# Two heads in one output tile, an earlier turn of the rows, and a cross query split on GpSimd alone

**Trace summary.** The page is one execution under the profiler, slowest core; times in us unless marked ns, Lnnn a source line. Parts: engine busy times, 40 slices in busy tenths (PEclk is TensorE's granted clock), DMA queues, the critical chain, the costliest instruction groups (busy, mean ns, idle before and its releaser), DMA issues.

```text
span 622.3 us, 11786 instructions
## 1 busy us (share of the span) xinstructions
PE 553.3 (89%) x4161; PEld 311.7 (50%) x4161; DVE 455.5 (73%) x1290; ACT 371.9 (60%) x682; POOL 126.1 (20%) x296
## 2 busy tenths in 40 slices
PE   4975887878888999999999999997999999999994
PEld 3753665656565455444545445464444444444441
DVE  2979776567667987878878888776558677776754
ACT  2542876667678788888888888885242242243220
POOL 1553133343334422202112020220010000000000
PEclk9986999789799999999999999999999999999998
DMA  8888868786532215152442508500431522513410
GB/s 188 202 191 176 204 147 184 178 182 162 151 68 66 48 32 113 41 115 58 85 94 47 116 18 135 128 11 6 171 108 57 183 71 77 163 53 106 152 35 17
DMA packets 45228, 67.43 MB, mean 108 GB/s; under 512 B 6450, under 2 KB 32218, under 8 KB 42458
## 3 DMA queue, kind: packets, MB, share of 16 engines
q1 hardware_dynamic: 42898, 62.55, 41.6%
q0 software_dynamic: 1280, 3.67, 2.0%
q10 hardware_dynamic: 992, 0.46, 0.3%
HBM read 55.39 MB, written 11.27 MB: 107 GB/s over the span
## 4 chain that ended last, share of the span: by engine, by line
PE 40%; issue 29%; ACT 12%; DMA 9%; DVE 6%; POOL 3%; SPq 0%; POOLq 0%; DVEq 0%; ACTq 0%
PE banks L774 12%; PE banks L755 8%; ACT q_region L1080 8%; PE banks L738 7%; DMA qc_d<-qc_parts 6%; PE banks L790 2%; ACT p_region L1069 2%; DMA qks_d<-kc_region 2%; ACT o_t L1075 1%; PE banks L800 1%; PE banks L784 1%; PE banks L758 1%; PE banks L812 1%; DMA kc_region<-in_ctx 1%; PE banks L795 1%
## 5 line engine op out<-in xcount | busy, mean ns | idle before, releaser
L1069 ACT ACTIVATE p_region<-banks 128x512 f32<-128x512 f32 (+1 forms) x384 | 193.2, 565 | 42.7 <-PE banks L758 21.0
L1243 DVE TENSOR_REDUCE row_max<-banks 128x1 f32<-128x512 f32 x256 | 160.5, 682 | 26.8 <-PE banks L738 22.7
L1238 DVE CUSTOM_DVE_ANT_0 banks<-banks,mask_qk 128x256 f32<-128x256 f32 (+1 forms) x256 | 84.8, 385 | 39.9 <-PE banks L738 37.5
L755 PE MATMUL banks<-q_region,kc_region 128*128 128x256 bf16 x512 | 96.8, 272 | 5.2 <-ACT p_region L1069 4.3
L1136 ACT ACTIVATE kc_region<-banks 128x512 f32<-128x512 f32 x64 | 38.2, 597 | 103.7 <-PE banks L967 103.6
L738 PE MATMUL banks<-kc_region,q_region 96*128 96x512 bf16 x256 | 97.4, 381 | 0.7 <-DVE row_max L1243 0.7
L1080 ACT CAST q_region<-banks 32x1024 bf16<-32x1024 f32 x64 | 64.3, 1004 | 25.0 <-PE banks L784 24.1
L1424 DVE TENSOR_TENSOR kc_region<-kc_region,banks 128x512 f32<-128x512 f32 x64 | 43.9, 687 | 43.5 <-PE banks L970 31.8
L755 PEld LDWEIGHTS banks<-q_region,kc_region 128*128 128x128 bf16 x512 | 48.3, 98 | 41.4 <-ACT p_region L1069 13.1
L774 PE MATMUL banks<-p_region,v_cross 128*9 128x256 f32 x1024 | 67.5, 382 | 0.0
L955 PE MATMUL banks<-kc_region,ks_region 128*128 128x512 f32 x128 | 65.3, 593 | 0.0
(11 more groups left out here) (149 smaller groups left out, 768.7 us busy)
## 6 DMA issues: line engine op xcount, KB each, us to landing
kc_region<-wt_d SPq DMA_DIRECT2D x128, 128.0 KB, 2.9
kc_region<-kc_d SPq DMA_DIRECT2D x24, 384.0 KB
q_region<-qks_d SPq DMA_DIRECT2D x72, 64.0 KB
ks_region<-qks_d SPq DMA_DIRECT2D x24, 192.0 KB
q_region<-qc_d SPq DMA_DIRECT2D x72, 64.0 KB
qks_d<-kc_region SPq DMA_DIRECT2D x16, 192.0 KB, 5.7
kc_d<-prep_region SPq DMA_DIRECT2D x8, 384.0 KB, 8.6
kc_region<-in_k_plain SPq DMA_DIRECT2D x3, 896.0 KB
```

The costliest lines, as they stand in the source:

```text
L755: mm = nc.tensor.matmul(bank[:, at:at + qs], k_stack[:, n, h, kt * P:(kt + 1) * P], q_stack[:, n, h, 0:qs], start=True, stop=not k.masked)
L1069: nc.scalar.activation(probs[k.name][:, g % 2, h % G, at:at + size], pass2_bank(x, fill)[:, 0:size], ACT.Exp).then_inc(s.p_ready, 1)
L1238: red = nc.vector.tensor_tensor_reduce(out=scores, in0=scores, in1=mask_qk[:].rearrange("p n k -> p (n k)")[:, 0:keys], scale=-1.0, scalar ...
L1243: red = nc.vector.tensor_reduce(row_max[:, j, h:h + 1], pass1_bank(x, fill)[:, at:at + keys], AX_X, ALU.max, negate=True)
```

**Starting point.**

| stretch of the span (us) | PE busy | DVE busy | ACT busy | POOL busy | granted clock | DMA share |
|---|---|---|---|---|---|---|
| 62 to 105 (self) | 36.83 of 43 | 32.81 | 34.86 | 11.43 | 0.97 | 0.79 |
| 105 to 150 (self) | 35.84 of 45 | 27.97 | 30.34 | 16.46 | 0.89 | 0.77 |
| 150 to 195 (self) | 36.97 of 45 | 29.34 | 33.54 | 19.22 | 0.92 | 0.42 |
| 254 to 420 (cross) | 160.49 of 166 | 135.66 | 140.29 | 28.86 | 1.00 | 0.37 |

**Reference program.**

```python
x = layernorm(x + self_attn(x, W_qkv, W_out))            # causal, -slope[h] * distance
x = layernorm(x + cross_attn(x, ctx, Wq, bq, Wk, bk, Wv, bv, Wo, bo))
# router: softmax over 40 experts, top 6 of score + bias, weights x 2.5;
# experts 32..39 pass x through
x = layernorm(x + sum_e w_e * (silu(x Wg_e) * (x Wu_e)) Wd_e + x * sum(w_32..39))
```

**Patch.** Heads h and h+8 share one output tile of 18 rows. The values of each pair lie as `[v_h, 1, 0 x 9, v_h+8, 1]`, and a slice of 18 gives either head with nine zeros for the other. All four groups accumulate into one PSUM bank, which ScalarE copies once per item (512 columns) in place of four times (256 columns); four output turns of 128x128 stand in place of eight, and the division is done in one step. The finish moves: normalised rows on GpSimd from t=10 to t=8, their turn from 14 to 12, the cross query from 15 to 14. GpSimd makes all three parts of the cross query, where ScalarE made the first, and the wait for the store before moves from the normalised rows to the split. In the preparation the copies of the values are done in two halves, and GpSimd also fills the zeros; `xn_t` shares `att_t`, and two of the key parts lie in another region.

```diff
-        v_self = sb("v_self", [P, B, NQT, H, VW])
-        v_cross = sb("v_cross", [P, B, NCT, H, VW])
+        v_self = sb("v_self", [P, B, NQT, HALF, VPAIR])
+        v_cross = sb("v_cross", [P, B, NCT, HALF, VPAIR])
...
-            nc.gpsimd.memset(v_self[:, :, :, :, HD:VW], 1.0).then_inc(ones_made, 1)
-            nc.gpsimd.memset(v_cross[:, :, :, :, HD:VW], 1.0).then_inc(ones_made, 1)
-            nc.gpsimd.memset(zeros[:], 0.0).then_inc(const_made, 1)
+            for v in (v_self, v_cross):
+                nc.gpsimd.memset(v[:, :, :, :, HD:VW], 1.0)
+                nc.gpsimd.memset(v[:, :, :, :, VPAIR - 1:VPAIR], 1.0)
+                nc.gpsimd.memset(v[:, :, :, :, VW:2 * VW], 0.0).then_inc(ones_made, 1)
...  (norm_rows)
                 if x.kind.masked:
                     after(pool, s.x_turned, f)
-                    after(pool, s.qc_stored, 16 * f)
...  (split_query)
+                after(pool, s.qc_stored, 16 * f)
                 pool.wait_ge(s.qc_ready, f + 2)
+                nc.gpsimd.tensor_copy(qc_parts[:, 0], qc[:]).then_inc(s.qc_step, 1)
+                pool.wait_ge(s.qc_step, f * 3 + 1)
                 nc.gpsimd.tensor_tensor(qc_rest[:], qc[:], qc_parts[:, 0], ALU.subtract).then_inc(s.qc_step, 1)
-                nc.gpsimd.tensor_tensor(qc_parts[:, 1], qc_rest[:], zeros[:], ALU.add).then_inc(s.qc_step, 1)
+                nc.gpsimd.tensor_copy(qc_parts[:, 1], qc_rest[:]).then_inc(s.qc_step, 1)
...  (GpSimd's batch)
                     if x and h % G == G - 1:
                         split_max(x, h // G)
                     if fin:
-                        if t == 10:
+                        if t == 8:
                             norm_rows(fin)
-                        elif t == 11:
+                        elif t == 9:
                             store_rows(fin)
-                        elif t == 15 and fin.kind.masked:
+                        elif t == 14 and fin.kind.masked:
                             split_query(fin)
...  (p_at_v)
-                    after(pe, s.ot_ready, b * NG + g)
+                    if g == 0:
+                        after(pe, s.ot_ready, b)
...
-                        mm = nc.tensor.matmul(pv_bank[32 * i:32 * i + VW, 0:qs], values[:, b, kt, G * g + i],
+                        mm = nc.tensor.matmul(pv_bank[32 * i:32 * i + 2 * VW, m * S:m * S + qs],
+                                              values[:, b, kt, G * m + i, VW * late:VW * late + 2 * VW],
                                               probs[k.name][:, g % 2, i, at:at + qs],
-                                              start=(c == 0), stop=(c == k.nkt - 1))
+                                              start=(c == 0 and g == 0), stop=(c == k.nkt - 1 and g == NG - 1))
...  (turn_outputs, one call at t=3 in place of two at t=3 and t=4)
-                for g in range(NG):
-                    mm = nc.tensor.transpose(misc[:, g * P:(g + 1) * P], o_t[:, g, j * P:(j + 1) * P], ident[:])
+                for j in range(NQT):
+                    for m in range(NG // 2):
+                        mm = nc.tensor.transpose(misc[:, (2 * j + m) * P:(2 * j + m + 1) * P],
+                                                 o_t[:, m, j * P:(j + 1) * P], ident[:])
...  (shared_bank)
+                elif t == 12 and fin and fin.kind.masked:
+                    pe.wait_ge(max_put, now.maxima_put(3))
+                    turn_x(fin)
                 elif t == 13 and nxt:
-                    pe.wait_ge(max_put, now.maxima_put(3))
+                    if fin and fin.kind.masked:
+                        pe.wait_ge(s.xt_ready, fin.b + 1)
+                    else:
+                        pe.wait_ge(max_put, now.maxima_put(3))
                     turn_max(nxt, 0)
                 elif t == 14 and fin and fin.kind.masked:
+                    pe.wait_ge(s.xt_ready, fin.b + 1)
                     pe.wait_ge(max_put, nxt.maxima_put(0))
-                    turn_x(fin)
-                elif t == 15 and fin and fin.kind.masked:
-                    pe.wait_ge(s.xt_ready, fin.b + 1)
                     cross_q(fin)
...  (copy_outputs, ScalarE)
-                act.wait_ge(s.pv_full, x.b * NG + (g + 1))
-                nc.scalar.copy(o_t[:, g], pv_bank[:, 0:S]).then_inc(s.ot_ready, 1)
+                if g == NG - 1:
+                    act.wait_ge(s.pv_full, x.b * NG + NG)
+                    nc.scalar.copy(o_t[:].rearrange("p m q -> p (m q)"), pv_bank).then_inc(s.ot_ready, 1)
...  (copy_cross_q, ScalarE)
-                nc.scalar.activation(qc_parts[:, 0], misc[:, 0:S], ACT.Identity, bias=bq_col[:], scale=SCALE)
+                after(act, sems["self"].qc_split, x.b)
                 nc.scalar.activation(qc[:], misc[:, 0:S], ACT.Identity, bias=bq_col[:], scale=SCALE)\
                     .then_inc(sems["self"].qc_ready, 1)
...  (finish_step, VectorE)
                 if t == 3:
-                    normalise(x, 0)
-                elif t == 4:
-                    normalise(x, 1)
+                    normalise(x)
                 elif t == 7:
                     add_rows(x)
                 elif t == 8:
                     dve.wait_ge(s.y_added, f + 1)
                     gather_stats(ln_stats, ln_sum, NQT, chain)
-                elif t == 9:
                     mean_and_variance(ln_mv, ln_stats, NQT, Chain(dve, s.ln_step, f + 1), s.var_ready)
```

More of the change, by code:

```diff
@@ L34 @@
 VW = HD + 1
+HALF = H // 2
+VPAIR = 3 * VW
 PARTS = 3
@@ L61 @@
 N_STACK = TERMS + PARTS
-N_CONST = 6
+N_CONST = 3
 PADE = 32
@@ L180, in __call__ @@
                 return self.region[:, self.at - n:self.at]
-        prep_region = sb("prep_region", [P, 6144])
+        prep_region = sb("prep_region", [P, (B - 2) * PARTS * SC // 2])
         prep, prep_early, prep_kc = Carve(prep_region), Carve(p_region), Carve(kc_region)
@@ L193, in decoder_layer @@
         qk_parts = [prep_kc(PARTS * S).bitcast(BF16).rearrange("p (a t) -> p a t", a=PARTS) for _ in range(PART_BUFS)]
-        kc_parts = [prep(PARTS * SC // 2).bitcast(BF16).rearrange("p (a t) -> p a t", a=PARTS) for _ in range(B)]
+        kc_parts = [carve(PARTS * SC // 2).bitcast(BF16).rearrange("p (a t) -> p a t", a=PARTS)
+                    for carve in (B - 2) * (prep,) + 2 * (prep_kc,)]
         assert prep_early.at <= 2 * G * (CROSS.width - SELF.width)
@@ L229, in decoder_layer @@
         neg_max = sb("neg_max", [P, NQT, P], BF16)
-        o_t = sb("o_t", [P, NG, S])
-        sum_inv = sb("sum_inv", [P, NQT, H])
+        o_t = sb("o_t", [P, NG // 2, S])
+        sum_inv = sb("sum_inv", [P, NQT * HALF, 2])
         att = sb("att", [P, NQT, D])
@@ L236, in decoder_layer @@
         ln_mv = sb("ln_mv", [P, NQT, 2])
-        ln_neg_mean = sb("ln_neg_mean", [P, NQT])
         ln_var = sb("ln_var", [P, NBT])
@@ L244, in decoder_layer @@
         x_res = sb("x_res", [P, NQT, D])
-        xn_t = sb("xn_t", [P, S])
+        xn_t = att_t
         qc = sb("qc", [P, S])
         qc_rest = sb("qc_rest", [P, S])
-        zeros = sb("zeros", [P, S])
         qc_parts = sb("qc_parts", [P, PARTS, S], BF16)
-        top8 = sb("top8", [P, NBT, 8])
-        tie = [sb(f"tie{n}", [P, NBT, PADE + ET]) for n in range(2)]
-        r_col = sb("r_col", [P, 4, NBT])
+        top8 = raw(NBT * 8).rearrange("p (n e) -> p n e", n=NBT)
+        tie = [raw(NBT * (PADE + ET)).rearrange("p (n e) -> p n e", n=NBT) for _ in range(2)]
+        r_col = raw(4 * NBT).rearrange("p (a n) -> p a n", a=4)
         zero_w = [sb(f"zero_w{n}", [P, NBT]) for n in range(2)]
@@ L268, in decoder_layer @@
         ones_made = sem("ones_made")
-        half_made, const_made = sem("half_made"), sem("const_made")
+        half_made, const_made, tie_made = sem("half_made"), sem("const_made"), sem("tie_made")
         in_loaded = [sem(f"in_loaded{b}") for b in range(B)]
@@ L588, in norm_rows @@
                 pool.wait_ge(s.var_ready, f + 1)
-                nc.gpsimd.tensor_scalar(ln_neg_mean[:].unsqueeze(2), ln_mv[:, :, 0:1], -1.0, 0.0, ALU.mult, ALU.add)
                 nc.gpsimd.tensor_scalar(ln_var[:, 0:NQT].unsqueeze(2), ln_mv[:, :, 1:2], EPS, 1.0, ALU.add, ALU.mult)\
@@ L598, in norm_rows @@
                     after(pool, s.x_turned, f)
-                    after(pool, s.qc_stored, 16 * f)
                 else:
+                    if x.first:
+                        pool.wait_ge(sems["self"].x_turned, B)
                     after(pool, s.x_stored, 16 * f)
                 for j in range(NQT):
-                    last = nc.gpsimd.tensor_scalar(x_new[:, j], ln_sum[:, j], ln_neg_mean[:, j:j + 1], ln_rstd[:, j:j + 1],
-                                                   ALU.add, ALU.mult)
+                    last = nc.gpsimd.tensor_scalar(x_new[:, j], ln_sum[:, j], ln_mv[:, j, 0:1], ln_rstd[:, j:j + 1],
+                                                   ALU.subtract, ALU.mult)
                 last.then_inc(s.x_ready, 1)
@@ L620, in split_query @@
                 s, f = sems["self"], x.b
+                after(pool, s.qc_stored, 16 * f)
```

(74 more changed lines are left out.)

**Estimate beforehand.** The prediction took a loop through the cross query's store to set the end of the middle self stage. Store wait 7 and output turns 8 gained, preparation 2 lost: 624 - 7 - 8 + 2 = 611 us, 598 to 621 with 8 chances in 10.

**Outcome.** The edit cost 1.7% of the run time.

The changed kernel takes 634.95 us (median of 4 runs, 630.28 to 640.50) against 624.46 us before. The ratio is 1.0169, with a 95% interval of 1.0101 to 1.0237: it is slower, by 1.0 to 2.4%. The run of 640.50 counts as a slow one and is left out of the ratio. The forecast was 611 us. The profiled execution took 633.68 us, with a span of 631.9 us.

A forecast was written before the change was run, and what follows sets the result against it.

The forecast's parts named there:

- the stall behind GpSimd's order: Self stage: GpSimd splits, waiting for the store, ahead of maxima TensorE awaits; 2.8 us in eight batches, 22 us; slower 0.08.
- the rival's 633 us: Slower-side case: GpSimd's split ahead of the second group of maxima costs 22 us against 13 gained; slower by over 1% 0.08.
- The wait for the store: Mid self stage: moving the wait from normalised rows to split gives back up to 3 x 3.4 = 10 us; 7 kept.
- The output turns: Four of eight turns go, about 0.5 us of TensorE per batch on the path: 16 x 0.5 = 8 us gained.
- The output copies: Three of four copies of 0.37 us go, but the next turn of maxima runs under them: counted as nothing.
- The preparation: Before the first input is ready: sixteen small VectorE copies and some 7 us of GpSimd memsets added, 2 us lost.

**Why the prediction was wrong.**

**The measured outcome.** The kernel went from 624.46 to 634.95 us because the change put GpSimd's finish work ahead of the next heads' maxima in its program order. GpSimd runs one list in order: the split of the cross query with its store issue (3.4 us from the first cast to the end of the issue) came to stand before one group of maxima, the residual add with the store of the rows (1.9 us) before another. TensorE waits in order for both groups, so an undisturbed self item grew from 17.7 to 20.6 us, with 2.05 us more in the quarter behind the cross query, 2.12 more in the one behind the rows, and 1.29 less in the other two. With both pieces put back behind the maxima, and nothing else undone, the kernel took 623.40 us, a ratio to before of 1.0019 (0.9993 to 1.0044). With the split alone put back it took 628.35. With the row store alone put back it took 634.21: the quarter lost 0.85 us, and the granted clock in another quarter fell from 1.00 to 0.73. The Trainium skill, "TensorE: Matmul & The Clock Gate", section "Architectural detail: the array is 16× 32×32, not 1× 128×128", has GpSimd as strict FIFO on each of its Q7 cores; the trace agrees, since the maxima start at 159.76 us, when the store issue before them ends (158.98 plus 0.77).

**The step that failed: the stall behind GpSimd's order was seen, priced and left out of the sum.** The prediction named it as the strongest way to the slower side, at 2.8 us in each of eight items and 633 us, and gave slower 8 chances in 100, although the diff shows the order and the trace of before the durations. Measured, it is 2.05 us behind the split, some 14 us over seven items. The quarter of the rows was not seen at all: it is 2.12 us longer, though the change moved the row store from behind the maxima of head step 11 to step 9. Of these, 0.85 us go when the store is put back. The other 1.26 stay even with both pieces back; in them TensorE waits 1.06 us for the rows, which it now turns two head steps earlier, and the old form of the rows, tried alone, gives back 0.45. That the rival's 633 us lies next to the measured 634.95 is partly luck: its price per item was too high, this second stretch is missing from it, and of the gains set against it the 4 us of the eight cross items did not come.

**The wait for the store: 7 us expected from moving it off the rows.** The mechanism was there. In the kernel before, three self items wrote their rows only when the store of the query before had landed, and TensorE's clock was 0.55 and 0.73 in the quarters that followed two of those waits. But the gain does not stay. With only this wait moved in the kernel before, the time was 623.57 us, a ratio of 0.9983 (0.9944 to 1.0022). One profiled execution of it was 5.2 us ahead at item 3 and 0.4 after item 4, where TensorE stood 5.30 us at the head at which the next item's stacks must be there; it was 4.2 ahead from item 5 on, where the kernel before stands 1.35 us at the same head. That such stalls are waits for loads is shown by the run that put both GpSimd pieces back and also queued the constant key rows and cross keys one self load later: 613.14 us, a ratio of 0.9828 (0.9753 to 0.9903), without the stalls of 2.67 and 8.57 us that the same kernel had with the loads in the old order. For the kernel with the wait moved alone it is argued from the same place in the item. The prediction saw that the DMA engines were 0.77 to 0.79 busy and still kept 7 of 10 us; the load that comes next had to be followed through.

**The output turns: 0.5 us off each of sixteen items, 8 us.** In the self items the quarter of the turns lost 1.08 us, but the wait for the earlier rows took most of it: with both GpSimd pieces put back an undisturbed item took 17.5 us where it took 17.7 before. In the eight cross items it gave nothing: that quarter was 5.96 us and is 5.94. The turns were on the path there, as assumed, but with half of them gone the chain goes over to VectorE, which takes 1.56 us from the turns to TensorE's next start (reciprocals, division, a row maximum) and is busy 5.52 us of the 5.94. No run tried another order of VectorE's work.

**The output copies: counted as nothing.** They are not quite nothing. One copy of 512 columns takes 0.585 us where the last of four took 0.372, and it stands right before a put; the cross quarter there grew by 0.23 us, seven times from item to item, about 1.6 us.

**The preparation: 2 us lost.** The first put came 1.9 us later (60.92 against 59.03 us), but in the five other kernels with the changed preparation it came at 59.2 to 59.7: most of the 1.9 is spread from run to run, and the step was sized too high. GpSimd's memsets of the zeros took 3.4 us, where 7 was assumed.

**What to carry to other kernels.**

When work moves earlier on an in-order engine, list what now stands behind it, and who waits in order for that: a side engine that is busy 22% of the span can hold the whole kernel for 2 us twice an item. When a wait is taken off a chain in a stage whose transfers are already busy 0.8 of the time, follow the next load to the point at which it is needed before counting the gain. Work taken off one engine in a stretch is worth only what the next fullest leaves: half a microsecond less on TensorE was worth nothing where VectorE was busy 5.5 us of 5.94.

**What the runs showed of the hardware.**

TensorE's granted clock took back small gains. After stalls of 8.57 and 9.47 us it stood at 0.62 and 0.54 for the next 7.80 and 5.89 us, between its two levels of 1.2 and 2.4 GHz and near the lower. But it also fell to 0.73 and 0.66 in the second quarter of items whose quarter before had 3.5 to 3.6 us of TensorE work in 6.9, while the slower changed kernel, with the same 3.5 us in 6.8, kept 1.00 from 100 to 180 us; why the one fell and the other did not is not shown. The Trainium skill, "TensorE: Matmul & The Clock Gate", section "What's actually happening", has throttled as the default that activity releases; the stretches behind the long stalls agree, as the clock is 0.62 for 7.80 us behind the stall of 8.57 and then 1.00.

On GpSimd, a row normalisation of 128x128 took 0.79 us as subtract and multiply with the mean read from the statistics tile, and 0.445 us as add and multiply with a negated mean in a tile of its own; which of the two differences does it was not tried. A cast of 128x256 to bf16 took 0.393 us as a copy where the same cast as an addition of zeros took 0.724.
